# Who copies the down tiles of the last feed-forward's tables, and where their first indices land

### Which function is being tuned?

```python
def _L1_ffn_ref(x, lut, gate_idx, up_idx, down_idx):
    def _ghost_linear(x, idx, lut):
        w = lut[idx]
        return jnp.einsum('bsh,oh->bso', x, w)
    gate = _ghost_linear(x, gate_idx, lut)      # idx 1376 x 512
    up = _ghost_linear(x, up_idx, lut)          # idx 1376 x 512
    h = jax.nn.silu(gate) * up
    return _ghost_linear(h, down_idx, lut)      # idx 512 x 1376

x = x + _L1_ffn_ref(_layernorm(x, axis=-1), lut, gate_idx, up_idx, down_idx)
```

### What does the change do?

The first two down tiles' indices are loaded after the eighth gate/up unit's, into the two halves of the buffer of centred rows (`xn`); the first four rows are therefore written only once both tiles are converted. One of the four copies of each down tile, the low part of the second half, is made by VectorE, after its masks of the next tile and ahead of its `low` of that step; TensorE waits for both engines' copies.

```diff
+            s_copied_dve = q.sem("copied_dve")
...
+            def raw_dn(d, rows):
+                if d < 2:
+                    words = xn[rows, 2:4, :] if d == 0 else xn[rows, 0:2, :]
+                    return words.bitcast(I32)
+                return table.idx[rows, :, d % 2 * 512:(d % 2 + 1) * 512]
+
+            def load_dn(sp, d):
+                for half in range(2):
+                    rows, row = dn_rows(d, half), d * P + half * HALF
+                    for copy in range(2):
+                        sp.dma_start(raw_dn(d, slice(copy * HALF, copy * HALF + rows))[:, half, :],
+                                     io["down_idxT"][row:row + rows, :]).then_inc(s_idx_dn[d % 2], 16)
...
-                for u in range(2, UNITS):
+                for u in range(2, 8):
                     sp.wait_ge(table.s_i16, u - 1)
                     table.load(sp, u)
-                for d in range(NF):
-                    if d < 2:
+                load_dn(sp, 0)
+                load_dn(sp, 1)
+                for u in range(8, UNITS):
+                    sp.wait_ge(table.s_i16, u - 1)
+                    table.load(sp, u)
+                for d in range(2, NF):
+                    if d < 4:
                         sp.wait_ge(table.s_i16, UNITS)
                     else:
                         sp.wait_ge(s_i16_dn, d - 1)
...
+                    load_dn(sp, d)
...
-                                         table.idx[:, :, d % 2 * 512:(d % 2 + 1) * 512], ACT.Copy).then_inc(s_i16_dn, 1)
+                                         raw_dn(d, slice(0, P)), ACT.Copy).then_inc(s_i16_dn, 1)
...
-                        for part in range(2):
+                        for part in range(2 - half):
...
                 def row(t):
                     act.wait_ge(s_shift, t // 4 + 1)
+                    if t < 4:
+                        act.wait_ge(s_i16_dn, 2)
...
+                def copy_dn(d):
+                    rows = dn_rows(d, 1)
+                    dve.wait_ge(s_used_dn, RING * (d + 1))
+                    if d == NF - 1:
+                        dve.wait_ge(s_zero, 2)
+                    nc.vector.tensor_copy(dn[HALF:HALF + rows, LO, d, :],
+                                          sums[1][HALF:HALF + rows, d % 2, :]).then_inc(s_copied_dve, 1)
...
                     statistics(UNITS - AHEAD + d)
+                    if d:
+                        copy_dn(d - 1)
                     for t in tokens(d - 1):
                         low(t)
-                for t in tokens(NF - 1):
-                    low(t)
+                copy_dn(NF - 1)
                 dve.wait_ge(s_lo, NT)
+                dve.wait_ge(s_copied_dve, NF)
...
-                        pe.wait_ge(s_copied_dn, 4 * (d - 1))
+                        pe.wait_ge(s_copied_dn, 3 * (d - 1))
+                        pe.wait_ge(s_copied_dve, d - 1)
```

### What does the profiler show before the change?

One profiled execution on the slowest core, in us unless ns is written; L12 is line 12 of the kernel. 1 busy time (PEld: TensorE's weight loads), 2 busy tenths in 40 slices (PEclk: granted clock), 3 DMA queues, 4 the chain that ended last, 5 costly groups with the idle time before them and its releaser, 6 DMA issues. The chain is left out here.

```text
span 2258.1 us, 46055 instructions
## 1 busy us (share of the span) xinstructions
PE 2010.5 (89%) x11878; PEld 1160.2 (51%) x11878; DVE 1539.5 (68%) x3514; ACT 1133.9 (50%) x2345; POOL 764.2 (34%) x1398
## 2 busy tenths in 40 slices
PE   2799999999999943999589999999999898999999
PEld 1455555555555521444356666666666553444444
DVE  7687788778877767999768777677666886221221
ACT  4566555655655546777544444435444578211211
POOL 1465555645555532655223333323333010000000
PEclk9899999999999976999689999999999999999999
DMA  4434433433344362000033432432423441000000
GB/s 172 98 75 85 103 74 65 107 84 75 70 85 112 65 205 89 0 0 0 10 85 62 103 53 57 106 52 56 85 57 60 110 123 54 1 19 19 0 19 19
DMA packets 367979, 153.01 MB, mean 68 GB/s; under 512 B 341824, under 2 KB 343872, under 8 KB 366336
## 3 DMA queue, kind: packets, MB, share of 16 engines
q1 hardware_dynamic: 367728, 151.73, 29.6%
q10 hardware_dynamic: 144, 0.00, 0.0%
HBM read 63.58 MB, written 4.21 MB: 30 GB/s over the span
## 5 line engine op out<-in xcount | busy, mean ns | idle before, releaser
L761 ACT ACTIVATE l0x_probs<-l0x_score,l0x_bias,l0x_gain_q 128x256 f32<-128x256 f32 x256 | 142.2, 565 | 215.5 <-DVE l0x_bias L898 214.9
L761 ACT ACTIVATE l1x_probs<-l1x_masked,l1x_bias 128x256 f32<-128x256 f32 x256 | 127.9, 500 | 159.6 <-DVE l1x_halves L933 88.6
L75 PE MATMUL l1x_proj<-l_xT,l1x_W 128*128 (+1 forms) x1536 | 182.3, 275 | 3.9 <-DVEq L1198 2.8
L75 PE MATMUL l0x_proj<-l0x_W,all_cT 128*128 (+1 forms) x768 | 178.4, 382 | 2.8 <-DVEq L1198 2.8
L75 PE MATMUL l0x_out<-l0x_W,l0x_oT 128*128 (+1 forms) x768 | 177.5, 381 | 0.0
L1100 POOL TENSOR_SCALAR l1x_recip_up<-l1x_recip,l1x_mask_now 128x2 f32<-128x2 f32 x128 | 45.9, 358 | 387.7 <-DVE l1x_recip L914 295.6
L75 PE MATMUL l1x_out<-l1x_W,l1x_oT 128*128 (+1 forms) x768 | 172.0, 381 | 0.0
L75 PEld LDWEIGHTS l1x_proj<-l_xT,l1x_W 128*128 (+1 forms) x1536 | 151.3, 99 | 38.4 <-issue 6.0
L75 PE MATMUL l0x_proj<-l0x_W,l_xT 128*128 (+1 forms) x768 | 171.0, 379 | 0.0
L933 DVE SCALAR_TENSOR_TENSOR l0x_halves<-l0x_probs,l0x_recip_up,l0x_halves 128x256 f16<-128x256 f32 x256 | 112.9, 482 | 52.0 <-POOL l0x_halves L1105 49.4
L933 DVE SCALAR_TENSOR_TENSOR l1x_halves<-l1x_probs,l1x_recip_up,l1x_halves 128x256 f16<-128x256 f32 x256 | 115.8, 493 | 35.6 <-POOL l1x_halves L1105 35.5
(11 more groups left out here) (249 smaller groups left out, 4419.0 us busy)
## 6 DMA issues: line engine op xcount, KB each, us to landing
mid_stage<-in_gu_idxT SPq DMA_DIRECT2D x32, 344.0 KB, 4.8
mid_stage<-in_wq SPq DMA_DIRECT2D x8, 1024.0 KB, 5.5
mid_stage<-in_wo SPq DMA_DIRECT2D x8, 1024.0 KB, 8.5
mid_stage<-in_down_idxT SPq DMA_DIRECT2D x42, 128.0 KB, 2.6
all_x<-in_x SPq DMA_DIRECT2D x4, 1024.0 KB, 14.8
f0w_late<-in_out_wT SPq DMA_DIRECT2D x4, 1024.0 KB, 11.1
out_x<-all_x SPq DMA_DIRECT2D x16, 256.0 KB, 2.0
mid_stage<-in_gate_wT SPq DMA_DIRECT2D x3, 1024.0 KB, 5.1
```

Source lines behind the costliest of these rows:

```text
L75: mm = pe.matmul(out, lhs(a, k), rhs(b, k), start=first and n == 0, stop=last and n == len(passes) - 1)
L761: ins = nc.scalar.activation(probs[:, h % 2, qt, :], src, ACT.Exp, bias=bias[:, h, qt:qt + 1], scale=gain_q[:, qt, h:h + 1] if rms else -1 ...
```

### How fast was the old version?

| | |
|---|---|
| median of 3 runs (lowest, highest) | 2258.14 us (2256.45, 2260.02) |
| profiled execution, its span | 2259.4 us, 2258.1 us |
| busy over the span | TensorE 89%, VectorE 68%, ScalarE 50% |
| 1840 to 1860 us: TensorE, VectorE, ScalarE busy; granted clock | 15.93, 15.37, 14.56 of 20 us; 0.83 |
| 1860 to 1900 us: the same | 33.65, 33.30, 39.08 of 40 us; 1.00 |
| wait of ScalarE for the first down tile's indices | 2.42 us, once |
| wait of VectorE's `low` for ScalarE's `high`, 1842 to 1910 us | 7.8 us in 7 waits, longest 1.5 |
| first matmul of the feed-forward itself | at 1909.91 us |

### Faster or slower?

New time over old: 0.9975, so close to no change.

The changed kernel took 2252.82 us (median of 22 runs), the kernel before 2259.61 us on the same chips: ratio 0.9975, 95% interval 0.9968 to 0.9982. By the ratio that is 5.65 us of 2259.61, and by its interval 4.1 to 7.2 us; the medians lie 6.79 us apart. The forecast was 4.8 us.

The account below looks back on a forecast made before the run. ScalarE sets the steady down tiles' step before the change, VectorE after it. The terms 1.2 + 0.6 - 1.2 + 2.1 + 1.5 + 0.6 = 4.8 us gave 2253.3 us, between 2250.3 and 2256.5.

Parts of the forecast that it names:

- The pause ahead of the first down sum: TensorE's 3.91 us idle between gate/up and down tables shrinks to about two copies, 2.62; some 1.2 us gained.
- The first sum: First down sum, 6.54 us against 3.63 later, may come out about 0.6 us shorter after a shorter pause.
- VectorE as the new limit: Steady down tiles: VectorE needs 4.90 us against 5.33 before, gaining 0.43 a tile, 2.1 us in five periods.
- The early tiles: Earlier down tiles, with statistics on VectorE too: 5.7 us a tile against 5.33, about 1.2 us lost.
- The tail: End of the down tiles: last sum starts 1.5 us earlier, three copies instead of four behind it give 0.6.
- The feared delay by the early indices: After the eighth unit: 1 MB of extra indices delays that table's next loads; with VectorE's copy at 1 us, about 2257.5 us.
- The feed-forward itself: After the tables: its matmuls wait for the whole stage, so all gains are on the path; no term of its own.

### Why was the prediction right in sum, and which terms were off?

The main cause of the gain is the copy that moved from ScalarE to VectorE. ScalarE set the step of the down tiles; with one of its four copies gone the step fell from 5.33 to 4.85 us for the later tiles. With the copy moved and the indices loaded as before, the time from the first down sum's end to the feed-forward was 50.51 us, exactly that of the changed kernel; with the indices moved and the copy left on ScalarE it was 52.95, that of the kernel before (52.97). So 2.46 us of schedule belong to the copy. In time, the copy alone gave a ratio of 0.9967 (0.9955 to 0.9979), the indices alone 0.9985 (0.9974 to 0.9995), both together 0.9975 (0.9968 to 0.9982). These intervals overlap, so it is the traces that part the two: from the end of the last gate/up sum to the end of the program the copy alone is 5.79 us shorter than before, the indices alone 2.39, both 6.53, one execution of each, with what the clock did in it.

Step by step:

- **The pause ahead of the first down sum, forecast to shrink by 1.2 us.** It shrank from 3.91 to 2.74, by 1.17. ScalarE's conversion of the first tile, now from indices long in place, ran at 1852.43 us, before the last gate/up sum ended at 1854.82, and only the two copies of 2.65 us were left in the pause.
- **The first sum, counted as 0.6 us shorter behind a shorter pause. This step is not borne out.** The sum was 1.23 us shorter in the two traces, 5.31 against 6.54. But two other kernels with the old loading show 5.13 and 5.04 behind pauses of 3.66 and 3.75 us, less than the 5.31 of all five kernels with the early indices and a pause of 2.74. What differs is how long TensorE stayed at the half clock in it (1.2 of 2.4 GHz, a granted clock of 0.50): the granted clock was 0.50 over the first 5.8 us of the sum in the kernel before, and over the first 3.0 us with the copy moved and the old loading, with 1.00 behind that in both. So the 1.23 cannot be put down to the indices.
- **VectorE as the new limit, 0.43 us gained per tile and 2.1 in five.** The mechanism held: VectorE was busy for 43.44 of 44 us, and a second copy given to it made the tile 5.64 us long and the kernel slower than before the change (1.0019, 1.0007 to 1.0031). From the sixth tile's masks to the eleventh's it was 1901.77 - 1875.13 = 26.64 us before and 1906.74 - 1882.48 = 24.26 after: 2.38 gained. VectorE's copy was 0.694 us, not the assumed 0.62; two low halves in a row take 1.29, less than two means. The Trainium skill, "VectorE: DVE Perf Modes", section "Why PSUM operands drop a tier", says that an fp32 operand in PSUM holds VectorE to its slowest mode. The trace agrees: 512 fp32 elements per partition from PSUM took 0.69 us, while a mask of 1024 fp16 elements per partition from SBUF took 3.25 / 8 = 0.41.
- **The early tiles, forecast to lose 1.2 us** because VectorE makes the statistics beside masks and copy. From the first sum's end to the sixth tile's masks the kernel before took 18.19 us, the changed one 19.61: a loss of 1.42. It is the copy's doing: with the copy alone the stretch took 19.62, with the indices alone 18.18. It was not spread over the tiles as forecast: 0.84 us were lost ahead of the third tile's masks and 0.66 in the next step, and the two steps behind, 5.28 and 5.30 us against 5.32 and 5.34, lost nothing.
- **The tail, forecast to gain 2.1 us because the last sum follows its masks and one copy fewer stands behind it. This term was too large:** 1.50. From the last masks' start to the feed-forward it was 8.14 us before and 6.64 after. The last sum follows its masks more closely (0.63 us behind them instead of 1.74, so 1.11 gained), but the final pause fell only from 2.78 to 2.40, not by a whole copy of 0.6, since the block's end comes 0.54 us after the later of the two engines' copies instead of 0.31.
- **The feared delay by the early indices.** It did not come: from the first gate/up sum to the end of the last it was 78.56 us after against 78.44 before, and VectorE's copy took 0.694 us, not 1.
- **The feed-forward itself, not in the sum.** The forecast took it as unchanged. In the traces its part is 346.52 us after and 348.19 before, 1.67 less, because its first matmuls ran at the full clock.

The terms of the schedule, forecast at 1.2 - 1.2 + 2.1 + 2.1 = 4.2 us, measured 1.17 - 1.42 + 2.38 + 1.50 = 3.63, less than the 4.1 to 7.2 us of the timed gain. The two places where the clock differs, 1.23 at the first sum and 1.67 at the feed-forward, bring the pair of traces to 6.53. So part of the timed gain seems to come from the clock; how much in an average execution is not shown, as each kernel has one trace. That the forecast's sum came close is partly luck: its tail was 0.6 us too large, and the 0.6 us that it put at the first sum are not shown to follow from the change.

What keeps the feed-forward's first matmuls at the full clock is not settled. Two theories were tried and neither is enough. It is not the length of the pause alone: behind 2.77 and 2.78 us two executions stayed at the full clock and two fell to the half clock. It is not TensorE's activity in the last tiles alone: with three of four transpositions left out in them it stayed at the full clock. All three executions with a pause of 2.40 us stayed there, which fits a higher chance behind a shorter pause, but three are few. A third explanation, that it matters when the pause comes, was not tested; what speaks for it is that the fall is not tied to the restart of the matmuls. In the kernel before it came 1.0 us behind the first of them; with the indices alone it came with the first (granted clock 0.54 in their first half microsecond); with two copies on VectorE it came ahead of it (0.50 already in the half microsecond before).

Nor does one execution stand for all of its kernel's. With each transposition made twice in the kernel before, the traced part from the last gate/up sum on was 2.41 us shorter than in the trace of the kernel before, and yet the kernel was as slow (1.0004, 0.9993 to 1.0014, at best 1.6 us faster). The Trainium skill, "TensorE: Matmul & The Clock Gate", section "What's actually happening", says that the number of slow matmuls at the start of a kernel varies from one run of it to the next. No run here shows that of these matmuls, with one trace of each kernel; the mean granted clock of the changed kernel's 22 executions did vary, from 0.961 to 0.966.

### What carries over to other kernels?

When the engine that sets the step gives work away, the gain ends where the engine that takes it becomes the limit: here 0.48 us per tile for a copy of 0.59, and a second copy given away cost 0.72 per tile. Add up the receiver's full row for each stage apart, since the same move lost 1.42 us in the tiles where VectorE also had the statistics. Early data pay only the part of the pause that nothing else fills: 2.42 us of waiting for indices were worth 1.17, because the two copies behind it had to wait for the sum anyway.

### What was not expected of the hardware?

A pause of TensorE of 2.4 to 2.8 us ahead of the feed-forward was followed by its first twelve matmuls in 2.75 us in some executions and in 4.30 or 4.44 in others. In the trace of the kernel before the granted clock fell to half about one microsecond after the matmuls had begun, not during the pause; in another it fell with the first of them. The difference is worth 1.67 us here, two thirds of what the moved copy gives in the schedule. Ahead of the first down sum, on the other hand, pauses of 2.74 us were followed by the half clock in all five kernels that had them: sixteen matmuls took 5.31 us there and 3.61 to 3.63 later.
